# A transformer kernel's first steps in a new order: modulation rows, stored pieces, idle matmuls and 36 waits

## The diff under test

The rows of sample 0 are also produced by two more matmuls that broadcast them to all partitions, and VectorE puts them straight into `mod`. The other rows still go through DRAM, but their reads are issued one in each step, as are those of `x[4:16]` after the first stack. VectorE runs its part of the modulation after the sums of sample 0. In the first steps other slots hold, ScalarE and GpSimd norm and modulate a unit one step ahead, and VectorE does the split of units 0 and 1. In every step SyncE issues the six parts in three pairs, each behind the semaphore of the piece that it stores last, rather than all six behind the last piece. VectorE gets 36 waits, each with a no-op, ahead of its steps; they wait for a semaphore that is already set. In step 49, the last but one, TensorE gets matmuls into an unused bank: 32 and 24 before the transpose of the last unit, 12 before each of its feed-forward's three parts.

```diff
-MOD_ROWS = (0, 1), (1, 4), (4, B)
...
+SLOTS_FIRST = {
+    "v": 0, "h turn": 1, "q, k": 2,
+    "x norm": 0, "h out": 1, "q out": 2, "k out": 2,
+    "h sums": 0, "vx": 1, "h norm": 2, "x sums": 2,
+}
+SLOTS_NEXT = {"x sums": 5}
...
+        if self.static and self.u < 0:
+            slots = {**slots, **(SLOTS_FIRST if self.u < -2 else SLOTS_NEXT)}
...
+            def load_mod(b):
+                ge(sp, s_mod, 16 * (b - 1))
+                sp.dma_start(mod[:, bass.ds(b, 1)].rearrange("p b r d -> p (b r d)"),
+                             mod_s[bass.ds(b, 1), :].broadcast_to([P, 6 * D])).then_inc(s_mod, 16)
...
             def body(f):
                 u, m = f.u, f.m
@@ -466,11 +484,17 @@
                 if f.post == 'f':
                     load_wp(u - 1 - UA, (m + 1) % 2, (m + 3) % RING)
                 if f.stack:
-                    sp.wait_ge(s_parts, a + 1)
+                    sp.wait_ge(s_qk, a + 1)
                     alone(sp)
                     ge(sp, s_stack, 32 * (a - 1))
-                    store(n, 0)
-                    store(n, 1)
+                    store(n, 0, 0)
+                    store(n, 1, 2)
+                    sp.wait_ge(s_second, a + 1)
+                    store(n, 0, 1)
+                    store(n, 1, 1)
+                    sp.wait_ge(s_parts, a + 1)
+                    store(n, 0, 2)
+                    store(n, 1, 0)
                 if f.ahead == 'f':
                     load_wq(u + 5 - UA, (m + 1) % 2)
                 if f.stack:
@@ -482,6 +506,10 @@
                     for which, stack in enumerate((qst, kst)):
                         lanes = qk_s[which, n].rearrange("(r l) i s -> (l i) r s", r=PAIRS)
                         sp.dma_start(stack[(m + 3) % RING][:], lanes).then_inc(s_stack, 16)
+                if f.static and u == -3:
+                    sp.dma_start(x[:, 4:B], xv[:, 4:B]).then_inc(s_x[1], 16)
+                if f.mods and not (f.static and u == -6):
+                    load_mod(u + 6)
...
+                    if f.static and u == -2:
+                        pool.wait_ge(s_parts, p)
                     ch.link(g.tensor_tensor(rem[:], qk[:], first, ALU.subtract))
-                    ch.link(g.tensor_tensor(second, qk[:], first, ALU.subtract))
+                    g.tensor_tensor(second, qk[:], first, ALU.subtract).then_inc(s_second, 1)
+                    pool.wait_ge(s_second, p + 1)
                     g.tensor_tensor(third, rem[:], second, ALU.subtract).then_inc(s_parts, 1)
+                def modulate(b):
...
+                    if f.static and b == 0:
+                        pool.wait_ge(s_mod0, 1)
+                    else:
+                        pool.wait_ge(s_mod, 16 * b)
+                    alone(pool)
+                    if f.static and b == 0:
+                        pool.wait_ge(s_w, 80)
+                    row = b if f.static else f.pb
+                    pool.wait_ge(s_xh, b + 1)
+                    ge(pool, s_xn, b)
+                    ch.link(g.tensor_tensor(h[:], xh[:], modrow(row, CA), ALU.mult))
+                    g.tensor_tensor(h[:], h[:], modrow(row, SA), ALU.add).then_inc(s_h, 1)
...
+                    if not (f.static and -4 < u < 1):
+                        modulate(p)
...
-                if f.prep:
+                if f.prep and f.static and u < 0:
+                    modulate(p + 1)
+                if f.prep and not (f.static and u < -2):
                     split()
...
+            def norm_x(f, b):
+                act.wait_ge(s_rstd["x"], b + 1)
+                ge(act, s_h, b)
+                for t in range(NT):
+                    src = x[:, b, t] if f.static else x[:, bass.ds(f.pb, 1), t].rearrange("p b d -> p (b d)")
+                    last = a.activation(xh[:, t], src, ACT.Identity, bias=nmr[:, t:t + 1], scale=rstd["x"][:, t:t + 1])
+                last.then_inc(s_xh, 1)
...
+                            if i == 0 and f.static and u < 0:
+                                norm_x(f, p + 1)
...
-            dve.wait_ge(s_modp, 1)
-            pmod = ps_s[0][0:B, :], ps_s[1][0:B, 0:6 * D - 512]
-            flat = mrows[:].rearrange("b r d -> b (r d)")
...
+            for _ in range(36):
+                dve.wait_ge(s_csig, 1)
+                alone(dve)
...
+            def modulation():
+                dve.wait_ge(s_mod0p, 1)
+                ve.tensor_copy(mod[:, 0, SA], ps_t[0][:, 0:D])
+                ve.tensor_scalar(mod[:, 0, CA], ps_t[0][:, D:2 * D], 1.0, None, ALU.add).then_inc(s_mod0, 1)
+                dve.wait_ge(s_modp, 1)
+                pmod = ps_s[0][0:B, :], ps_s[1][0:B, 0:6 * D - 512]
+                flat = mrows[:].rearrange("b r d -> b (r d)")
+                ve.tensor_copy(flat[:, 0:512], pmod[0])
+                ch.link(ve.tensor_copy(flat[:, 512:6 * D], pmod[1]))
+                for r in (CA, CB):
+                    ve.tensor_scalar(mrows[:, r], mrows[:, r], 1.0, None, ALU.add)
+                gates = mrows[:, GA::3]
+                ch.link(ve.tensor_scalar(msign[:], gates, 0.0, 2.0, ALU.is_ge, ALU.mult))
+                ch.link(ve.tensor_scalar(msign[:], msign[:], -1.0, None, ALU.add))
+                ch.link(ve.scalar_tensor_tensor(gates, gates, -1.0, gates, ALU.mult, ALU.max))
+                ve.scalar_tensor_tensor(gates, gates, 0.25, msign[:], ALU.max, ALU.mult).then_inc(s_modr, 1)
+                dve.wait_ge(s_mod0p, 2)
+                rest = ps_t[1][:].rearrange("p (r d) -> p r d", d=D)
+                ve.tensor_copy(mod[:, 0, GA:SB + 1], rest[:, 0:2])
+                ve.tensor_scalar(mod[:, 0, CB], rest[:, 2], 1.0, None, ALU.add)
+                ch.link(ve.tensor_copy(mod[:, 0, GB], rest[:, 3]))
+                gates = mod[:, 0, GA::3]
+                ch.link(ve.tensor_scalar(x2[:], gates, 0.0, 2.0, ALU.is_ge, ALU.mult))
+                ch.link(ve.tensor_scalar(x2[:], x2[:], -1.0, None, ALU.add))
+                ch.link(ve.scalar_tensor_tensor(gates, gates, -1.0, gates, ALU.mult, ALU.max))
+                ve.scalar_tensor_tensor(gates, gates, 0.25, x2[:], ALU.max, ALU.mult).then_inc(s_mod0, 1)
+            def split(b, n):
+                dve.wait_ge(s_qk, b + 1)
+                first, second, third = (parts[:, n, :, i] for i in range(PARTS))
+                ch.link(ve.tensor_tensor(rem[:], qk[:], first, ALU.subtract))
+                ve.tensor_tensor(second, qk[:], first, ALU.subtract).then_inc(s_second, 1)
+                dve.wait_ge(s_second, b + 1)
+                ve.tensor_tensor(third, rem[:], second, ALU.subtract).then_inc(s_parts, 1)
...
+                        if f.static and u == -5:
+                            modulation()
...
+                if f.prep and f.static and u < -2:
+                    split(p, m % 2)
...
+            of_unit_0 = csig[:, 1, 0:1].broadcast_to([P, P])
+            te.matmul(ps_t[0][:, 0:2 * D], of_unit_0, wmod[:, 0:2 * D], start=True, stop=True).then_inc(s_mod0p, 1)
             te.matmul(ps_s[0][0:B, :], csig[:, 1], wmod[:, 0:512], start=True, stop=True)
             te.matmul(ps_s[1][0:B, 0:6 * D - 512], csig[:, 1], wmod[:, 512:6 * D], start=True, stop=True).then_inc(s_modp, 1)
+            te.matmul(ps_t[1][:, 0:4 * D], of_unit_0, wmod[:, 2 * D:6 * D], start=True, stop=True).then_inc(s_mod0p, 1)
             pe.wait_ge(s_modr, 1)
             pe.wait_ge(s_const, 4)
+            def idle_work(n):
+                for _ in range(n):
+                    te.matmul(ps_s[0][:, 0:P], identb[:], identb[:], start=True, stop=True)
...
+                end = f.static and u == U + 1
...
+                            if end:
+                                pe.wait_ge(s_cn, U)
+                                idle_work(32)
+                                pe.wait_ge(s_var["r"], U)
+                                idle_work(24)
...
+                        if end:
+                            idle_work(12)
...
+                            if end and t == 0:
+                                idle_work(12)
...
-POOL_A, POOL_F = 44, 38
+POOL_A, POOL_F = 40, 34
```

More of the change, by code:

```diff
@@ L93 @@
 }
-def due(kind, name, c):
-    return kind is not None and c == {'a': SLOTS_A, 'f': SLOTS_F}[kind].get(name)
+SLOTS_FIRST = {
[3 rows of a table added]
+}
+SLOTS_NEXT = {"x sums": 5}
 class Chain:
@@ L146, in __init__ @@
         self.u, self.m = u, m
+        self.static = isinstance(u, int)
         def has(d):
@@ L160, in __init__ @@
         self.ahead = kind(5) if has(5) else None
+        self.mods = kind(6) == 'a' and (phase is not None or 0 <= u + 6)
         self.post = kind(-1) if has(-1) else None
@@ L182, in __init__, with due @@
         self.nmrow = clip(u + 2, 0, U)
+    def due(self, kind, name, c):
+        if kind is None:
+            return False
+        slots = {'a': SLOTS_A, 'f': SLOTS_F}[kind]
+        if self.static and self.u < 0:
+            slots = {**slots, **(SLOTS_FIRST if self.u < -2 else SLOTS_NEXT)}
+        return c == slots.get(name)
 def walk(eng, body, gate, chain=None, a_per=0, f_per=0):
```

(78 more changed lines are left out.)

42 lines of the change are left out of this document (11 added, 31 removed).

## The computation

```python
mod = (_silu(L0_c) @ L0_wmod).reshape(16, 6, 1, -1)
sa, ca, ga, sb, cb, gb = mod[:, 0], ..., mod[:, 5]
ga = (2 * (ga >= 0) - 1) * jnp.maximum(jnp.abs(ga), 0.25)   # gb likewise
h = _layernorm(x) * (1 + ca) + sa
x = x + ga * attention(h)          # 16 heads of 8, softmax over 256 keys, residual inside
h = _layernorm(x) * (1 + cb) + sb
x = x + gb * top2_of_4_experts(h)  # each: attention, layernorm, 128-512-128 feed-forward, layernorm
```

## The kernel as it stood

| quantity | value |
|---|---|
| time, median of 3 (range) | 915.13 us (913.32 to 915.95) |
| profiled execution, its own time | 911.6 us |
| span of its trace | 909.5 us |
| mean granted TensorE clock | 0.986 |
| busy share PE / DVE / ACT / POOL | 86% / 80% / 70% / 60% |

### Its profile

One profiled execution on the slowest core, in us unless ns is written; L12 is line 12 of the kernel. 1 busy time (PEld: TensorE's weight loads), 2 busy tenths in 40 slices (PEclk: granted clock), 3 DMA queues, 4 the chain that ended last, 5 costly groups with the idle time before them and its releaser, 6 DMA issues.

```text
span 909.5 us, 27216 instructions
## 1 busy us (share of the span) xinstructions
PE 777.7 (86%) x8012; PEld 430.4 (47%) x8012; DVE 731.8 (80%) x1799; ACT 636.5 (70%) x1350; POOL 546.5 (60%) x823
## 2 busy tenths in 40 slices
PE   1368888888778788799999999999999999999984
PEld 0123334434334344356556555556556555565553
DVE  3187999989988878788888888888888888889543
ACT  1214878768768668677777777787787787787761
POOL 4654667767755434346576576577567567665644
PEclk9999999999999999899999999999999999999997
DMA  6934234342334445565665765665665666655120
GB/s 188 321 121 125 84 119 130 108 136 83 116 115 122 126 120 174 148 190 177 199 207 155 206 204 150 213 200 153 209 195 163 204 190 175 195 177 175 47 93 12
DMA packets 189941, 141.54 MB, mean 156 GB/s; under 512 B 9508, under 2 KB 178596, under 8 KB 189876
## 3 DMA queue, kind: packets, MB, share of 16 engines
q1 hardware_dynamic: 187604, 139.43, 50.6%
q10 hardware_dynamic: 2272, 1.31, 0.5%
HBM read 99.50 MB, written 40.42 MB: 154 GB/s over the span
## 4 chain that ended last, share of the span: by engine, by line
POOL 31%; issue 28%; PE 20%; DVE 13%; POOLq 3%; DMA 2%; ACT 2%; SPq 0%; DVEq 0%; ACTq 0%
DVE nmax L843 6%; PE ps_c L946 5%; PE ps_t L972 5%; POOL parts L547 4%; POOL rem L546 4%; PE ps_m L1061 2%; PE ps_f L1076 2%; POOL resid L594 2%; POOL z L603 2%; POOL h2t L587 2%; POOL z L602 2%; POOL rstd_r L540 2%; PE ps_s L976 1%; PE ps_f L1082 1%; POOL nb L584 1%
## 5 line engine op out<-in xcount | busy, mean ns | idle before, releaser
L843 DVE TENSOR_REDUCE nmax<-ps_s 128x2 f32<-128x512 f32 x768 | 504.8, 681 | 79.1 <-PE ps_s L976 76.4
L654 ACT ACTIVATE prob<-ps_t 128x512 f32<-128x512 f32 x768 | 431.7, 601 | 126.9 <-PE ps_t L972 114.1
L972 PE MATMUL ps_t<-qst,kst 64*128 64x256 bf16 x1536 | 268.4, 276 | 51.2 <-DVE nmax L843 43.3
L976 PE MATMUL ps_s<-kst,qst 64*128 64x256 bf16 x1536 | 275.6, 281 | 9.6 <-DVE nmax L843 5.3
L946 PE MATMUL ps_c<-prob,vx 128*32 128x256 f32 x3072 | 210.3, 391 | 0.0
L972 PEld LDWEIGHTS ps_t<-qst,kst 64*128 64x128 bf16 x1536 | 98.1, 94 | 226.8 <-DVE nmax L843 113.0
L946 PEld LDWEIGHTS ps_c<-prob,vx 128*32 128x32 f32 x3072 | 82.9, 110 | 68.5 <-issue 31.4
L976 PEld LDWEIGHTS ps_s<-kst,qst 64*128 64x128 bf16 x1536 | 97.2, 95 | 24.7 <-DVE nmax L843 14.1
L546 POOL TENSOR_TENSOR rem<-qk,parts 128x512 f32<-128x512 f32 x48 | 55.8, 1163 | 66.3 <-ACT parts L712 66.3
L1076 PE MATMUL ps_f<-y1T,wp 128*128 128x256 f32 x256 | 70.6, 399 | 4.6 <-ACT hid L689 3.3
L533 POOL TENSOR_TENSOR veps_f<-mv_f,epsc 128x2 f32<-128x2 f32 x32 | 6.2, 195 | 103.0 <-DVE mv_f L767 103.0
(11 more groups left out here) (134 smaller groups left out, 1134.4 us busy)
## 6 DMA issues: line engine op xcount, KB each, us to landing
qst<-qk_s SPq DMA_DIRECT2D x48, 512.0 KB, 4.2
kst<-qk_s SPq DMA_DIRECT2D x48, 512.0 KB, 5.3
wp<-wp_d SPq DMA_DIRECT2D x32, 579.0 KB, 3.9
qk_s<-parts SPq DMA_DIRECT2D x96, 192.0 KB, 3.3
qk_s<-parts SPq DMA_DIRECT2D x96, 128.0 KB, 3.1
rows<-row_d SPq DMA_DIRECT2D x32, 384.0 KB, 4.6
wq<-wq_d SPq DMA_DIRECT2D x32, 193.0 KB, 2.3
mod<-mod_s SPq DMA_DIRECT2D x16, 384.0 KB, 7.1
```

What stands on the lines that cost most here:

```text
L654: a.activation(prob[:, c % 8], ps_t[c % 2][:], ACT.Exp, scale=SCALE).then_inc(s_exp, 1)
L843: ve.tensor_reduce(nmax[:, (m if c >= LAG else m + 1) % 2, :, j], ps_s[c % 2][:].rearrange("p (t k) -> p t k", t=NT), AX.X, ALU.max, negat ...
L972: scored = te.matmul(ps_t[c % 2][:, t * S:(t + 1) * S], kst[m][rows_o, r, t * P:(t + 1) * P], qst[m][rows_o, r], start=True, stop=True)
L976: last = te.matmul(ps_s[c % 2][:, t * S:(t + 1) * S], qst[i][rows_o, r, t * P:(t + 1) * P], kst[i][rows_o, r], start=True, stop=True)
```

## Measured

Change in run time: -1.3%.

The changed kernel takes 902.66 us (median of four, 902.19 to 907.31), the kernel before 914.37 us in the same comparison; the ratio is 0.9874 (0.9849 to 0.990). The medians lie 11.7 us apart. The profiled execution of the changed kernel took 902.19 us, with a span of 899.9 us. It is the quickest of its four.

A forecast was written before the change was run, and what follows sets the result against it. Before the first score one chain of latencies was taken to bind the kernel, not any engine's work. The forecast was 915.1 - 11 (start) - 2 (end) = 902 us, with a range of 896 to 909.

The forecast's parts named there:

- The total: Whole kernel: 11 us less at the start and 2 at the end, from 915.1 to 902 us; faster by over 0.3% 0.91.
- The trip of unit 0's rows: Start: without the trip through DRAM unit 0's modulation starts near 12 us instead of 17.18; 5 us gained.
- The stores: Start: split on VectorE overlapping the first pairs of stores 2.5 us, last store's quicker landing 3 us, stack 0.5 us gained.
- fewer reads over the stores: Start: with the reads spread out the last store lands in about 3.3 us instead of 6.33; 3 us gained.
- What limits the start now: Start: unit 1's chain and VectorE's reductions in the next two steps follow at their old pace; most of 11 us kept.
- The end: Last matmuls: idle matmuls in the waits return about 2.5 us of TensorE's lowered clock, less 0.5 for those in the way.
- The 36 waits: Some 2 us ahead of the first sums; risk: moved VectorE loop code loses 0.4 us in some 40 steps, about 918 us.
- The loops: Loops: pairs of stores leave earlier, but no wait there ends with a stack; counted as 0.

## Review

### Why the prediction was right, and where it was not

**The main cause.** The kernel became faster because the first exponential comes 10.3 us sooner (65.8 us against 76.0). Two parts of the change are shown to carry this, and the second can lose all of it. Unit 0's modulation rows no longer go through DRAM: put back there, with nothing else altered, the first exponential came 4.4 us later. And the reads of the other fifteen rows and of twelve samples no longer stand ahead of the first stores in SyncE's order: put back there, it came 10.3 us later and the kernel took 913.47 us, a ratio of 0.9998 to the kernel before. The two overlap, so they are not to be added.

**The total.** I forecast 902 us and 902.66 was measured, but the closeness is partly luck. I forecast a gain of 13 us; the medians differ by 11.7 and the traced executions by 9.6. At the start, terms that were too large and too small cancelled, and the loss in the attention loop was not in the sum at all.

**The trip of unit 0's rows.** I forecast modulation near 12 us, and it started at 12.25. But I counted the whole 5 us. Only 3.3 reached the next step: the sums of h started at 15.48 us instead of 18.80, since VectorE was still at work on the modulation rows until 15.5 us. The engine that the rows were moved to is the one that unit 0 needs next.

**The stores.** I counted 2.5 us for the split on VectorE and for stores in pairs, 3 us for a quicker landing and 0.5 for the stack. The three pieces took 2.2 us on VectorE (24.11 to 26.26) instead of 3.6 on GpSimd. The last store landed 2.05 us after its issue (26.98 to 29.03) instead of 6.33, where I had taken 3.3 from the page's median. In all the stack was read 11.7 us sooner (29.03 against 40.71), though q and k were ready only 3.3 us sooner (22.51 against 25.84): 8.4 us behind q and k, more than the 5.5 I had for split and stores. The mechanism "fewer reads over the stores" was right. With the reads back ahead of the stores the landing took 6.30 us again, and SyncE issued its first store at 29.3 us although the first pieces were there from 24, and the six issues took 6.6 us instead of 3.3. In the kernel before, that late first issue cost nothing yet: the reads had been issued by 28.4 us, and the pieces were there only at 31.1. The reads would have taken the gain of the earlier pieces away. The pairs by themselves are small: with one release behind the last piece the stores left 2.4 us later and the first maximum started 0.24 us later.

**What limits the start now.** This step failed. I said that unit 1's chain would follow at its old pace. It followed faster: ScalarE took up its q 10.6 us after unit 0's (33.14 against 22.51) instead of 13.8 (39.65 against 25.84). In the kernel before, GpSimd modulated unit 1 only behind the split of unit 0, at 31.06 us; now it did so at 22.20 us, with the split on VectorE. At the old pace the first maximum would have come some 3 us later, by my estimate; no run shows it, as this part was not taken back alone. Even so unit 1 became the limit. The stack's read was issued at 29.4 us, and such reads took 5.0 us where TensorE waited for one (31.51 to 36.5 us with the six stores behind one release), so it was there near 34.5 us by my estimate. The first maximum started at 37.1, when VectorE had split unit 1 and added its v, 9.5 us sooner than before the change, and by the first exponential it was 10.3. That capped the gain, and near my sum of 11 us only because the terms missed in both directions.

**The end.** I forecast 2 us, from 2.5 of quicker matmuls less 0.5 for idle ones in the way. Between the traces it is 1.6 us, and without the idle matmuls the stretch is 1.8 us longer. The same sixteen matmuls took 2.07 us with them and 3.79 without. Right in kind, a little large.

**The 36 waits.** This step failed too. I gave them some 2 us of cost ahead of the first sums and no use, and named them as the way to a slower kernel, by moving VectorE's loop code. They move it, and that is what saves the result. Without them the kernel took 932.25 us, 29.6 us more and 2.2% slower than before the change. In the expert loop VectorE then stood still for 4.0 to 4.1 us at each of the five re-entries, against 0.4, while packets of instructions were moved (21 from 470 to 800 us, against none). In the turn that I looked at TensorE ran out of work for 3.7 us, and its granted clock fell to 0.50, half of 2.4 GHz, for 6.8 us. The steps grew from 17.1 to between 22.0 and 23.3 us. With the same 36 waits put where VectorE is idle anyway, the expert units took 532.4 us again, so it is the place of the code and not the delay. The delay itself is 0.8 us at the sums (8.67 us against 7.88). The waits win nothing over the kernel before, whose expert units took 532.5 us; they undo what the change's new instructions ahead of the loop would have done. The Trainium skill, page "Runtime: NRT & Kernel Launch", section "Instruction fetch mechanics", says that the instruction memory of most engines holds two blocks of 16 KiB, and that a taken branch to a place outside them has to wait for a transfer. The trace agrees as far as it goes: stalls at re-entries alone, beside instruction packets. It does not show which addresses the two blocks held.

**The loops.** I counted 0. The expert units gained 0.4 us. The attention units lost 2.7 us between the traces and up to 6.3 in the variants. In the changed kernel VectorE waited 2.5 us for issue at the one re-entry of the attention loop (169.7 us), and neither the kernel before nor the one without waits has this wait there. So the place that suits the expert loop does not suit this one. But this wait does not explain the loss: the kernel without it took 272.7 us for the attention units, no less than the changed kernel with 272.3. The loss goes with the time at the low clock: 6.8 us of it before, 13.7 in the changed kernel, 17 to 27 in the others. Which is cause and which effect stays open. Whether the profiled executions are typical is open too: three executions of the changed kernel took 902.2 to 903.1 us and a fourth 907.3, so that 2.7 us between two traces may be no effect of the change.

### What to carry to other kernels

In the start of a kernel follow the latency of the first item, and look at the queue of the engine that issues its transfers: a read that nobody needs yet can cost the first store its turn, and make it slower to land (6.3 us here against 2.05). When instructions are added ahead of a loop, compare the time of the loop's re-entry steps before and after; a long "issue" wait at each turn, with packets on an instruction queue inside the loop, is the sign that went here with badly placed code. A few no-ops ahead of the loop can be worth more than the change itself: 29.6 us here against 11.7. Judge a part of a kernel by cutting the trace at instructions that all versions have, since the times here also carried 2 to 4 us from stretches that the edit did not touch. When work moves to another engine, ask what it frees on the old one: GpSimd without the split reached unit 1 sooner, and I had not counted that.

### What the runs showed of the hardware that was not expected

- A stalled re-entry costs more than its stall: 3.7 us more of VectorE's waiting went with a step 4.9 to 6.2 us longer, and TensorE came back at a granted clock of 0.50, for 3.4 us twice and for 6.8 us three times.
- Issuing a DMA is not of fixed cost. One broadcast read of 384 KB took SyncE 0.43 us to issue, and another 6.24 us while earlier reads were in flight. In four traces the long issue is the one right behind the read of samples 4 to 15: 6.57 us in the kernel before, 6.24 with the reads together, 4.58 in the changed kernel and 4.57 with one release. In the changed kernel it lasts from 31.43 to 36.01 us, and the first store of unit 1 leaves at 36.12. Six stores took 3.28 us in the changed kernel and 6.59 behind the reads.
- The mean granted clock misleads at the start. It is 0.986 before and 0.955 after, although the changed kernel is faster. Four matmuls of the q and k projection in the chain of the kernel before and then of the changed kernel, each in an early step:

```profile
70.53 2.00 PE ps_m L1061 x4
```

```profile
60.29 2.00 PE ps_m L1154 x4
```

The windows show a granted clock of 1.00 for the first and 0.50 for the second, and both took 2.00 us; later, in stretches at 1.00, such four take 1.06. The durations say that TensorE was slow in both kernels at that time. The clock records of the kernel before begin only at 89.2 us, and its views show 1.00 ahead of that, the PEclk digits of its page and its mean too.
